# A depthwise convolution layer on 8 cores: the centre's high halves go into the stack by DMA instead of by VectorE

## What was changed

For images 2 to 15 the two copies of `split`'s high half into partitions 0 to 31 and 32 to 63 of block 0 of `stacked` are issued as DMAs by SyncE, one step after the image is normalised, between the two high stacking transfers of the directions and the low one. VectorE's two copies per image are gone. The semaphore is one per stack buffer, and counts 16 per transfer.

```diff
-        centre_hi = sem("centre_hi")
+        centre_hi = [sem(f"centre_hi{s}") for s in range(ER)]
...
+        def wait_centre_hi(eng, m):
+
+            wait(eng, centre_hi[m % ER], 32 * len([i for i in range(2, m + 1) if i % ER == m % ER]) if m > 1 else 0)
...
+            def stack_high(m):
+
+                wait_centre_free(sp, m)
+                for copy in range(2):
+                    sp.dma_start(stacked[CEN * copy:CEN * (copy + 1), m % ER, 0, BASE:BASE + SPAN],
+                                 split[0:CEN, m % NR, 0, 0:SPAN]).then_inc(centre_hi[m % ER], 16)
...
                     if i == 0:
                         for copy in range(2):
                             stack_directions(sp, m, copy)
+                        stack_high(m)
                     if i == 1:
                         stack_directions(sp, m, 2)
...
-                    wait(act, centre_hi, 2 * (m - NR - 1))
+                    wait_centre_hi(act, m - NR)
...
-            def stack_high(m):
-
-                dve.wait_ge(stack_zeroed[m % ER], ZEROED[m % ER])
-                wait_centre_free(dve, m)
-                dve.wait_ge(hi_made, NCH * (m + 1))
-                for copy in range(2):
-                    nc.vector.tensor_copy(stacked[CEN * copy:CEN * (copy + 1), m % ER, 0, BASE:BASE + SPAN],
-                                          split[0:CEN, m % NR, 0, 0:SPAN]).then_inc(centre_hi, 1)
...
-                for m in range(2, B):
-                    if t == normalised_step(m) + 2:
-                        stack_high(m)
...
-                        wait(pe, centre_hi, 2 * (last // NCH - 1))
+                        wait_centre_hi(pe, last // NCH)
```

## The computation

```python
v = gn(x)                                   # 32 groups, per image
yc = dwconv(v[:, :32], cen_tensor)          # 3x3
yh, yv, yd1, yd2 = 5-tap line convolutions of v's four sets of 24 channels
out_cen = cen2cen @ yc + par2cen @ (yh + yv) + dia2cen @ (yd1 + yd2)
out_dirs = [cen2dir @ yc + dir2dir @ t for t in (yh, yv, yd1, yd2)]
return x + concat([out_cen] + out_dirs)
```

## Where the time went without the edit

| | |
|---|---|
| median of 3 runs | 279.61 us |
| the profiled execution | 280.34 us, span of its slowest core 278.5 us |
| TensorE | 208.9 us busy (75%) |
| VectorE | 225.7 us busy (81%) |
| of it L637, the centre's high halves | 26.6 us, 28 copies |
| ScalarE, GpSimd | 172.7 us (62%), 127.7 us (46%) |
| DMA rings of the kernel's own transfers | 65.56 MB, 75.6% of 16 engines' span |
| SyncE's longest waits | 24.0 us for VectorE's low half of the centre, 18.8 us for a store to land |

### Profiler output for the unedited kernel

One profiled execution on the slowest core, in us unless ns is written; L12 is line 12 of the kernel. 1 busy time (PEld: TensorE's weight loads), 2 busy tenths in 40 slices (PEclk: granted clock), 3 DMA queues, 4 the chain that ended last, 5 costly groups with the idle time before them and its releaser, 6 DMA issues.

```text
span 278.5 us, 7068 instructions; the slowest of 8 cores (271.9 to 278.5 us)
## 1 busy us (share of the span) xinstructions
PE 208.9 (75%) x2636; PEld 105.3 (38%) x2636; DVE 225.7 (81%) x462; ACT 172.7 (62%) x273; POOL 127.7 (46%) x159
## 2 busy tenths in 40 slices
PE   0014691986997697859977697939996999897993
PEld 0012350442454243524544233624454445453430
DVE  7989986694899699976999596994999699875574
ACT  8135596492697397665869293863876689841330
POOL 9525655272485255642647172652466365620000
PEclk9999888695999799997999797986998899999999
DMA  6954999898658788897878787896867576766436
GB/s 151 293 201 131 258 222 226 287 229 247 228 149 274 261 265 295 253 300 235 265 251 238 257 259 276 262 300 214 265 211 263 167 233 211 278 193 248 188 139 253
DMA packets 19745, 66.00 MB, mean 237 GB/s; under 512 B 3040, under 2 KB 7008, under 8 KB 19712
## 3 DMA queue, kind: packets, MB, share of 16 engines
q1 hardware_dynamic: 19712, 65.56, 75.6%
HBM read 19.09 MB, written 18.87 MB: 136 GB/s over the span
## 4 chain that ended last, share of the span: by engine, by line
DMA 28%; SPq 23%; PE 20%; DVE 18%; ACT 5%; issue 4%; ACTq 0%
DMA y_sb<-yc_sb 11%; SPq L297 10%; PE y_ps L826 9%; DMA out<-images 9%; SPq L331 8%; PE out_ps L838 6%; DMA images<-x 4%; DVE piece_stats L556 4%; PE yc_ps L811 4%; SPq L314 3%; DMA stacked<-split 3%; DVE tap_max L668 3%; ACT split L465 2%; DVE stacked L637 2%; DVE images L655 2%
## 5 line engine op out<-in xcount | busy, mean ns | idle before, releaser
L409 POOL TENSOR_TENSOR split<-xn_piece,split 128x480 f16<-128x480 f32 (+1 forms) x75 | 81.8, 1092 | 97.4 <-ACT split L465 93.0
L826 PE MATMUL y_ps<-stacked,dir_w 128*32 128x480 f16 (+1 forms) x1600 | 104.8, 389 | 10.9 <-DMA stacked<-split 10.9
L480 ACT ACTIVATE y_sb<-y_ps,y_scale 128x480 f16<-128x480 f32 (+1 forms) x80 | 51.2, 642 | 77.5 <-PE y_ps L826 77.5
L838 PE MATMUL out_ps<-y_sb,mix_w 128*128 128x480 f16 (+1 forms) x240 | 58.8, 369 | 26.0 <-DMA y_sb<-yc_sb 25.4
L643 DVE SCALAR_TENSOR_TENSOR y_sb<-y_ps,y_scale,y_sb 128x480 f16<-128x480 f32 (+1 forms) x80 | 54.6, 684 | 21.1 <-ACT y_sb L480 20.8
L826 PEld LDWEIGHTS y_ps<-stacked,dir_w 128*32 128x32 f16 x1600 | 47.5, 101 | 47.1 <-issue 18.9
L465 ACT ACTIVATE split<-images,norm_bias,norm_scale 128x480 f16<-128x480 f32 (+1 forms) x80 | 60.3, 763 | 2.3 <-DVE norm_bias L598 2.3
L655 DVE SCALAR_TENSOR_TENSOR images<-out_ps,images 128x480 f32<-128x480 f32 (+1 forms) x80 | 48.0, 630 | 12.3 <-PE out_ps L838 12.0
L811 PE MATMUL yc_ps<-stacked,cen_w 128*32 128x480 f16 (+1 forms) x720 | 54.1, 394 | 4.5 <-DVE yc_sb L648 4.4
L459 ACT ACTIVATE xn_piece<-images,norm_bias,norm_scale 128x480 f32<-128x480 f32 (+1 forms) x73 | 55.7, 764 | 1.5 <-DVE norm_bias L598 1.4
L556 DVE BATCH_NORM_STATS2 piece_stats<-images 128x6 f32<-128x480 f32 (+1 forms) x80 | 49.2, 628 | 4.3 <-DMA images<-x 4.1
(11 more groups left out here) (50 smaller groups left out, 79.8 us busy)
## 6 DMA issues: line engine op xcount, KB each, us to landing
stacked<-split SPq DMA_DIRECT2D x48, 449.6 KB
images<-x SPq DMA_DIRECT2D x15, 720.0 KB, 7.1
out<-images SPq DMA_DIRECT2D x15, 720.0 KB, 5.9
images<-x SPq DMA_DIRECT2D x15, 432.0 KB, 7.6
out<-images SPq DMA_DIRECT2D x15, 432.0 KB, 3.9
y_sb<-yc_sb SPq DMA_DIRECT2D x64, 60.0 KB, 5.4
images<-x SPq DMA_DIRECT2D x2, 480.0 KB, 6.6
out<-images SPq DMA_DIRECT2D x4, 240.0 KB, 2.4
```

Of the source, the lines that this page charges most:

```text
L409: nc.gpsimd.tensor_tensor(rows(split[:, m % NR, 1, :], at, ROWS[c]), xn(t).rearrange("p (r w) -> p r w", w=HW), rows(split[:, m % NR, 0, : ...
L480: nc.scalar.activation(y_sb[:, t % YS, 0, 0:n], y_ps[:, t % YR, 0:n], ACT.Identity, scale=y_scale[:, 0:1]).then_inc(y_hi_made, 1)
L826: mm = nc.tensor.matmul(y_ps[32 * g:32 * (g + 1), t % YR, 0:ROWS[c] * HW], dir_w16[:, k, :], rows(stacked[:, m % ER, 1 + g, :], BASE + off ...
L838: mm = nc.tensor.matmul(out_ps[:, t % OR, 0:n], mix_w16[:, w, :], y_sb[:, t % YS, y, 0:n], start=(k == 0), stop=(k == 2))
```

## Measured

The edit cost 10.9% of the run time.

The kernel after takes 309.5 us (308.32 to 312.69, 4 runs) against 279.38 us before: the ratio is 1.109, with a 95% interval of 1.103 to 1.115. That is slower by 30.1 us. The profiled core's span went from 278.5 to 307.0 us. Some runs fall in a slower state of the chip, so ratios and differences are between fast runs, and beside the first four experiments the kernel before is then 278.3 us (7 fast runs), where the median of all its 13 runs is 279.8 us.

The account below looks back on a forecast made before the run. No compute engine was taken as full; waits on transfers and SyncE's issuing queue, pacing about half the images, bound the kernel. Issues 17 us plus landings 2 to 4 us, less VectorE's relief, came near +10 us: 290 us, between 280 and 302 us.

Parts of the forecast that it names:

- The queue that issues the transfers runs a closed loop of one image: SyncE's queue, mid-run: period 15.63 us, 6.4 us of store and 9.2 us of issuing; paces about half the images.
- 2.4 us more issuing per image: SyncE's loop, behind the first two stacking transfers: two more issues at 1.2 us each lengthen it by about 2.4 us.
- The issues are worth 17 us in all: SyncE's queue over 14 images: 34 us if it set the pace everywhere, 17 us as it paces about half.
- The 4.3 MB are worth 2 to 4 us of later landings: Rings 75.6% busy: 4.3 MB added to 65.6 MB delays moves that the mixing matmuls wait for by 2 to 4 us.
- VectorE's relief is worth 5 to 10 us: 28 copies, 26.6 us, off VectorE: about 5 us gained, up to 5 us more where the queue waits for its products.
- The way to the other side: New issues fall into SyncE's waits for VectorE, a third of the relief shows: about 271 us; chance 0.13 for faster.

Follow-up runs that it names:

- the first four experiments: Kernel before plus SyncE spare transfers, 512 B rows: 292.58 us; 4,272 B rows: 304.72 us; kernel before without high copies: 279.47 us; kernel after, transfers issued by ScalarE: 303.67 us.

## Looking back

### Why the forecast had the right direction and a third of the size

The main cause of the 30.1 us (279.4 to 309.5 us) is the two new transfers per image themselves: first their bytes, 4.3 MB more in rings that were 75.6% busy, and second the time in which their issues hold SyncE's queue. With the same two full transfers issued by ScalarE the kernel still took 303.7 us, about 25 us over the kernel before: SyncE's program was then as before, and ScalarE's issuing was not the reason, since short rows (512 B in place of 4,796 B) issued by it took 281.5 us against 280.0 us. With short rows issued by SyncE, and VectorE's copies kept, it took 292.6 us, 14.3 us over. The two shares overlap (25 + 14 is more than 30). That they do so because both feed the same queue's loop is argued, not shown.

- **The queue that issues the transfers runs a closed loop of one image (store, its landing, the load into the slot, moves and stacking, the next store), and this paces about half of the images**: right in part. An image took 15.8 us before and 18.1 us after in the middle of the run, and 14.2 and 15.9 us from its first store to its fifteenth. Issuing the loads two steps later, so that SyncE no longer stands for the stores, took the kernel after from 309.5 to 294.9 us, and the one before only from 279.8 to 274.6 us. So 9 to 10 us of the 30 pass through the stores' landing; 20.3 us are left when it is out of the way, and then the mixing matmuls' wait for the moves is what is seen (36.5 us). The forecast also read the store's whole 6.4 us as standing; behind that store the queue still issued two moves and the other half's store, and stood 3.0 us (123.18 to 126.17 us).
- **2.4 us more issuing per image**: right for the one image compared (6.28 us between the first and the third stacking issue, 3.88 us before). The pair took 3.4 us, more than forecast, but the next issue got shorter.
- **The issues are worth 17 us in all**: near; with short rows, whose issues are as long (1.71 us), they were 14.3 us. Beside the full bytes, taking them off SyncE gave back only about 5 us.
- **The 4.3 MB are worth 2 to 4 us of later landings**: this is the step that failed most. The forecast gave no working for it. Rows of 4,272 B in place of 512 B, from the same queue, added 12.1 us; the full change stands 16 us above the short rows (30.1 against 14.3 us), and the full rows issued by ScalarE cost 25 us. On ScalarE's own queue the 4.3 MB took 6.8% of the rings over 300.6 us, which is 20.4 us or 210 GB/s, where the kernel's 65.56 MB before went at 311 GB/s (75.6% of 278.5 us). And a ring that is 76% busy on average has bursts: with ScalarE issuing, the moves' longest landing went from 7.7 to 12.6 us, and two moves on the chain of waits, issued behind stacking transfers and a load, took 10.2 and 11.2 us. The Trainium skill (DMA: Bandwidth & Descriptors, Issuing engines are not separate DMA queues) states that transfers from several issuing engines run on the same 16 DMA engines and interleave, and that a second issuer saves only the time of issuing. These runs agree: another issuer gave back about 5 us of 30.
- **VectorE's relief is worth 5 to 10 us**: failed. With the two copies dropped and nothing in their place the kernel took 279.5 us, ratio 1.0002 (0.994 to 1.006). VectorE was 81% busy and 18% of the chain of waits, but without those 1.9 us per image it waited longer for ScalarE's high half of the direction results (31.0 us in place of 20.8 us), which waits for TensorE. Nor was the kernel with the copies kept beside rows of 4,272 B any slower than the change (304.7 against 309.5 us). A share of the chain tells who was on it, not what is gained by taking work off it, when other waits end close behind.
- **The way to the other side** (the issues fall into SyncE's waits for VectorE, about 271 us): no run showed it. SyncE stood 24.0 us for VectorE's low half of the centre before and 22.0 us after; the new issues did not eat those waits.

The forecast's sum was 17 + 3 - 10 = +10 us, with the relief at the top of its 5 to 10 us. By the runs it is about 14 for the issues, 16 for the full rows on top of them, and 0 for the relief. The bytes were put 13 us too low and the relief 10 us too high; the issues, 3 us too high, hid a little of that.

One term was missing: that TensorE might wait for the new transfers themselves. In most of the run it doesn't, but the first time, for image 2, its centre taps stood 4.8 us and went on 0.4 us after the second transfer had landed (9.6 us after its issue). Where VectorE's copies were kept beside rows of 4,272 B, the same taps stood 1.1 us, and that kernel took 304.7 us, 4.8 us less than the change. How these 4.8 us divide between that wait and the other 11% of the bytes was not separated.

Not settled is how much of the rows' cost comes from ring time and how much from the order in which the moves stand behind bursts; no run spread the transfers over the image. Nor is the part of TensorE's clock: the mean granted clock fell from 0.926 to 0.882 on the profiled cores, and the same 2636 matmuls were busy 216.7 us in place of 208.9 us. Part of these 7.8 us may lie on the path.

### What to carry to other kernels

Price a transfer that you add by three numbers from the trace: how long its issue holds the queue behind what stands there already, the ring time of its own form, and the landing of the transfers behind it that somebody waits for. Here, rings that were 75.6% busy in a kernel of chained waits had no spare quarter: 6.6% more bytes cost 16 us on top of the issues, and 25 us without them on SyncE. And before you count an engine's relief, ask what ends the waits right behind it: here 28 us off an engine that was 81% busy were worth nothing. Look at the start of the run by itself as well: there the new transfer landed 9.6 us after its issue, VectorE's copy in its place had taken 0.8 us (median), and TensorE stood 4.8 us for it.

### What the hardware showed that was not expected

- How long an issue lasted went with what stood ahead of it on its queue, not with its bytes: a 32-row transfer behind two 96-row ones on SyncE's queue took 1.71 us with 512 B rows and 1.69 us with 4,796 B rows (medians of 28), and 0.59 us on ScalarE's otherwise empty queue.
- The same 1,344 packets took 0.7% of the rings' time with 512 B rows and 6.8% with 4,796 B rows when issued by ScalarE; here the ring time follows the bytes, not the packets.
- TensorE's granted clock, a mean of 0.926 on the profiled core before, was 0.882 after, in a kernel whose TensorE stands longer for transfers; in the stretch from 60 to 260 us it was 0.92 and 0.85, both between its two levels (0.5 and 1, that is 1.2 and 2.4 GHz). What this adds to the loss was not separated.
